# Predicated copies in place of a mask product and fold, row factors in PSUM, and both convolutions ahead of the loop

## The chip, the cores and the metric

The kernel runs on all 8 cores of one Trainium2 chip, one image per core, with the same program and no exchange between cores. The metric is device microseconds of the slowest core, from launch to the last store. The kernel before has 68.67 us as the median of 3 runs (68.64 to 69.27).

## The reference

Each image has 64 channels on a 16 x 16 grid: 256 tokens. Two residual blocks follow each other.

The first is a deformable convolution on the channel-normalised image. A 3 x 3 convolution gives, for 8 channel groups and 9 taps, a row and a column offset and an attention logit; softmax runs over the 9 taps. Each group is then sampled bilinearly at the shifted position of each tap, and the samples are weighted and mixed.

```
off = conv2d(x, w_off, b_off)                  # (B, G, KK, 2, H, W), G = 8, KK = 9
attn = softmax(conv2d(x, w_attn, b_attn), axis=taps)
py = base_y + off[..., 0];  px = base_x + off[..., 1]
samp = bilinear_sample(xg, py, px)             # zero outside the image
x = x + einsum(samp, attn, w_out) + b_out
t = t + sum over the two best experts of gate * (silu(y @ w1) * (y @ w2)) @ w3    # y = layernorm(t)
```

The second block is a mixture of 16 experts per token, of which the two with the highest gate logits count.

## The kernel before

**Layout.** Tokens lie on the 128 partitions, so an image is two tiles (j = 0, 1). A unit is one tile and one tap, 8 samples (groups) per token; there are 18 units, and two units make a group of the main loop (n = 0 to 8).

**Sampling without a gather.** The image rows are covered by 5 windows of 4 rows, three rows apart. For a sample, the hat functions of its 4 row distances and of the 16 column distances are multiplied into 64 weights (`build_weights`, L253: row factor `wrow` times column factor `hcol`). TensorE transposes these weights (`transposes`, L804), ScalarE copies them out of PSUM (`evacuate`, L676), and TensorE multiplies them with all five windows (`window_products`, L820). Each sample then has 8 channels from each of 5 windows, of which one window is right. VectorE multiplies the 640 values of a group with a mask that is the attention share in the right window and zero elsewhere (`pick`, L476), and sums over the windows (`fold`, L489).

**Front of a tile** (`front`, L408). VectorE compares the row position with four limits (`beyond`), counts (`wcount`, the window's number), takes the row in the window (`trow`), its distances to the 4 rows (`hrow`, L427), and the softmax maximum and difference. ScalarE makes the exponentials; `wrow` (L457) is the row hat times the exponential. `front_sums` makes the sums, `chosen` (window number equal to the count) and the reciprocal; GpSimd makes the mask (`pick_mask`, L335). GpSimd also makes the column distances (`col_distances`, L320), and ScalarE turns them into hats (L665, L667).

**Order.** All orders are written out by hand, one list for each engine, with semaphores between them. TensorE: warm-up products (`WARM`, L744), image transposes, `conv_pos(0)`, `conv_xl(0)` (columns and logits), the windows, `conv_pos(1)`, the transposes of unit 0, `conv_xl(1)`, then the loop, in which a group's transposes stand before the window products of the group before it. The weights are built by VectorE (groups 1, 3, 4 and half of 0) and GpSimd (2, 5 to 8 and the other half of 0). Loads go out on SP's queue: `x_tok`, `wp`, `wxl`, the experts' weights; ScalarE's queue takes the positions (`img_c`) and the small constants (`cst`).

**After the loop.** Tile 0's samples are transposed and mixed inside the loop (`tail_transposes`, `tail_conv`, groups 5 to 7), normalised and transposed back; then come eight rounds of four experts: `hidden` on TensorE (L890), Silu on ScalarE, `hid` on VectorE (L596), `expert_out` on TensorE, and the weighted sum on VectorE (L615). Tile 1's tail stands among the first rounds.

**PSUM.** Eight banks: row positions in 0, columns and logits in 1, image and windows in 2 and 3 (later the weight transposes), window products in 4 to 7.

Of the kernel before, what the change touches and what calls it, by code (L numbers as in the profile page):

```python
# [18 lines left out]
U32 = mybir.dt.uint32  # L19
# [29 lines left out]
WARM = (17, 4)  # L49
# [3 lines left out]
COL_PARTS = (((0, 2 * G), (2 * G, 4 * G), (4 * G, SAMPLES)), ((0, 3 * G), (3 * G, 6 * G), (6 * G, SAMPLES)))  # L53
# [24 lines left out]
FRONT = Steps("beyond", "count", "trow", "drow", "px", "amax", "ash", "wrow", "asum", "arec")  # L78
# [4 lines left out]
def block_kernel(nc, x_tokens, w_pos, w_xl, positions, small, w_out, gate, gate_bias, w1, w2, w3, out):  # L83
    with ExitStack() as ctx:
# [45 lines left out]
        trow = sb("trow", [P, TILES, SAMPLES])  # L130
# [5 lines left out]
        aexp = sb("aexp", [P, TILES, KK, G])  # L136
        asum = sb("asum", [P, TILES, G])
        arec = sb("arec", [P, TILES, G])
        chosen = sb("chosen", [P, TILES, SAMPLES, WINS])
        mask = sb("mask", [P, TILES * SAMPLES, WINS])  # L140
# [4 lines left out]
        prod = [sb(f"prod{i}", [P, 2 * G, CG, WINS]) for i in range(2)]  # L145
# [33 lines left out]
        POS_BANK, XL_BANK, IMG_BANK, WIN_BANK = 0, 1, 2, 3  # L179

        TR_BANK, MM_BANK, TAIL_BANK, OUT_BANK = 2, 4, 0, 1
# [34 lines left out]
        s_front = [sem(f"s_front{j}") for j in range(TILES)]  # L216
# [3 lines left out]
        s_arow = sem("s_arow")  # L220
        s_abscol = sem("s_abscol")
        s_hcol = sem("s_hcol")
        s_absrow = sem("s_absrow")
        s_hrow = sem("s_hrow")
        s_chosen = sem("s_chosen")
        s_mask = sem("s_mask")
        s_wgt = [sem(f"s_wgt{n}") for n in range(GROUPS)]
        s_wgt_second = sem("s_wgt_second")
# [4 lines left out]
        s_samp = sem("s_samp")  # L233
# [18 lines left out]

        def build_weights(eng, n, units):  # L253

            first = 2 * n
            lo, hi = G * (units[0] - first), G * (units[-1] + 1 - first)
            shape = [P, hi - lo, ROWS, W]
            s = slice(G * units[0], G * (units[-1] + 1))
            return eng.tensor_tensor(wgt[n % WGT_BUFS][:, lo:hi], wrow[:, s, :].unsqueeze(3).broadcast_to(shape),  # L259
                                     hcol[:, s, :].unsqueeze(2).broadcast_to(shape), ALU.mult)  # L260

        def wait_build(eng, n, units):

            for u in units:
                j, k = divmod(u, KK)
                eng.wait_ge(s_front[j], FRONT["wrow"])
# [26 lines left out]
        def _(pool):  # L293
# [26 lines left out]
            def col_distances(j, part):  # L320
# [3 lines left out]
                pool.wait_ge(s_front[j], FRONT["px"])  # L324
# [5 lines left out]
            def build(n, units):  # L330
                wait_build(pool, n, units)
                follow(P, s_wgt[n] if n else s_wgt_second, 1)
                build_weights(nc.gpsimd, n, units).then_inc(s_wgt[n] if n else s_wgt_second, 1)

            def pick_mask(j):  # L335

                pool.wait_ge(s_chosen, j + 1)
                pool.wait_ge(s_front[j], FRONT["arec"])
                follow(P, s_mask, j + 1)
                nc.gpsimd.tensor_tensor(  # L340
                    mask[:, SAMPLES * j:SAMPLES * (j + 1), :].rearrange("p (k g) v -> p k g v", g=G),
                    chosen[:, j].rearrange("p (k g) v -> p k g v", g=G),
                    arec[:, j].unsqueeze(1).unsqueeze(3).broadcast_to([P, KK, G, WINS]), ALU.mult).then_inc(s_mask, 1)
# [32 lines left out]
        def _(dve):  # L376
# [31 lines left out]
            def front(j):  # L408

                done = s_front[j]  # L410
# [583 lines left out]
```

## Time and profile before

| | us |
|---|---|
| median of 3 runs | 68.67 |
| profiled execution | 69.04 |
| its span on the slowest core, 1 | 66.5 |
| spans of the 8 cores | 63.6 to 66.5 |
| busy: PE, DVE, ACT, POOL | 50.9, 51.8, 28.3, 25.6 |

The span runs from a core's first to its last instruction. Busy times are sums over the whole span, whose stages have different limits, so a high share does not say that an engine sets the time in a given stage. A timeline row gives the start, the time, the engine, the line, the operation with its tiles and sizes, how many instructions are merged, and in brackets how long the engine had been idle and what released it.

### The profile page before, as it was taken

How to read it: one execution, taken by the hardware profiler on the slowest of the kernel's cores; microseconds unless marked ns; L12 is line 12 of the kernel's file. 1: busy time of each engine (PE TensorE's matmuls, PEld its weight loads, DVE VectorE, ACT ScalarE, POOL GpSimd, SP SyncE). 2: the span in 40 equal slices, each digit the busy share in tenths (PEclk: the TensorE clock that was granted, in tenths of full speed). 3: DMA queues.
4: the chain of work that ended last, by engine and by line, in shares of the span. 5: the costliest groups of instructions: out<-in, count | busy, mean ns of one | idle time of the engine just before them, and what ended most of it. 6: DMA issues, size and time to landing. Idle time of an engine off the chain costs nothing.

```text
span 66.5 us, 2016 instructions; the slowest of 8 cores (63.6 to 66.5 us)
## 1 busy us (share of the span) xinstructions
PE 50.9 (76%) x799; PEld 43.5 (65%) x799; DVE 51.8 (78%) x143; ACT 28.3 (43%) x61; POOL 25.6 (38%) x33
## 2 busy tenths in 40 slices
PE   3989096079979990499999999995894899759510
PEld 2756095069678980489888898994683899648400
DVE  4846829999999999930879646699995869999780
ACT  0703008991299887036973734306403133330200
POOL 5183007778969889999800020030003003000000
PEclk9999999975799999856999999999999999999996
DMA  0789899920000000000000000000000000000000
GB/s 0 164 45 298 181 237 191 277 58 0 0 0 0 0 15 0 0 0 0 0 10 0 5 0 0 10 0 0 0 10 0 0 0 0 10 20 0 0 0 20
DMA packets 1552, 2.57 MB, mean 39 GB/s; under 512 B 772, under 2 KB 1160, under 8 KB 1416
## 3 DMA queue, kind: packets, MB, share of 16 engines
q1 hardware_dynamic: 1392, 2.43, 17.1%
q8 instruction: 6, 0.10, 0.7%
q10 hardware_dynamic: 152, 0.02, 0.3%
q14 instruction: 2, 0.02, 0.1%
HBM read 2.39 MB, written 0.07 MB: 37 GB/s over the span
## 4 chain that ended last, share of the span: by engine, by line
DVE 47%; PE 26%; issue 10%; DMA 10%; ACT 2%; SPq 1%; POOL 1%; DVEq 0%
DMA wxl<-in_w_xl 10%; PE banks L831 9%; PE banks L816 7%; DVE samp L491 7%; DVE wgt L259 7%; DVE acc L615 6%; DVE prod L484 5%; DVE hid L596 4%; PE banks L890 3%; DVE hrow L427 3%; DVE wrow L457 3%; PE banks L774 2%; ACT silu L733 2%; PE banks L859 1%; PE banks L904 1%
## 5 line engine op out<-in xcount | busy, mean ns | idle before, releaser
L816 PE MATMUL banks<-ident,wgt 128*128 128x128 f32 x72 | 10.9, 296 | 5.3 <-DVE wgt L259 5.0
L680 ACT ACTIVATE wgt_t<-banks 128x512 f32<-128x512 f32 x18 | 10.6, 594 | 9.5 <-PE banks L816 5.3
L831 PE MATMUL banks<-win,wgt_t 128*64 128x80 f32 x288 | 12.9, 247 | 0.0
L816 PEld LDWEIGHTS banks<-ident,wgt 128*128 128x128 f32 x72 | 8.4, 150 | 6.7 <-DVE wgt L259 5.3
L831 PEld LDWEIGHTS banks<-win,wgt_t 128*64 128x64 f32 x288 | 11.5, 147 | 1.3 <-issue 0.8
L259 POOL TENSOR_TENSOR wgt<-wrow,hcol 128x1024 f32<-128x1024 f32 (+1 forms) x6 | 12.0, 2028 | 0.4 <-DVE wrow L457 0.4
L484 DVE TENSOR_TENSOR prod<-banks,mask 128x640 f32<-128x640 f32 x9 | 7.3, 814 | 4.3 <-PE banks L831 4.3
L733 ACT ACTIVATE silu<-banks 128x512 f32<-128x512 f32 x8 | 4.8, 597 | 11.5 <-PE banks L890 11.5
L890 PE MATMUL banks<-y_ch,w12s 64*128 64x128 f32 x128 | 9.0, 283 | 0.0
L890 PEld LDWEIGHTS banks<-y_ch,w12s 64*128 64x128 f32 x128 | 7.7, 187 | 0.6
L326 POOL TENSOR_TENSOR hcol<-px,cst 128x384 f32<-128x384 f32 (+2 forms) x5 | 5.9, 1193 | 5.5 <-DVE amax L437 4.9
L491 DVE TENSOR_REDUCE samp<-prod 128x128 f32<-128x640 f32 x9 | 7.1, 808 | 0.0
L904 PE MATMUL banks<-w3s,hid 128*64 128x64 f32 x128 | 5.5, 228 | 1.9 <-DVE hid L596 1.9
L904 PEld LDWEIGHTS banks<-w3s,hid 128*64 128x64 f32 x128 | 4.4, 137 | 3.0 <-DVE hid L596 2.6
L596 DVE TENSOR_TENSOR hid<-silu,banks 128x512 f32<-128x512 f32 x8 | 5.4, 680 | 1.2 <-ACT silu L733 1.2
L259 DVE TENSOR_TENSOR wgt<-wrow,hcol 128x1024 f32<-128x1024 f32 (+1 forms) x4 | 6.1, 1525 | 0.0
L615 DVE SCALAR_TENSOR_TENSOR acc<-banks,disp,acc 128x64 f32<-128x64 f32 x28 | 6.0, 274 | 0.0
L348 POOL TENSOR_TENSOR rstd<-var_eps,minus_half 128x1 f32<-128x1 f32 x2 | 1.1, 550 | 12.5 <-DVE var_eps L510 12.5
L665 ACT ACTIVATE hcol<-hcol 128x384 f32<-128x384 f32 (+2 forms) x6 | 3.1, 517 | 4.3 <-DVE hcol L434 4.3
L747 PE MATMUL banks<-warm 128*128 128x256 bf16 x21 | 4.0, 366 | 1.1 <-DVE warm L377 1.1
L354 POOL TENSOR_TENSOR gexp<-euler,gdif 128x1 f32<-128x1 f32 x2 | 1.1, 548 | 8.7 <-DVE gdif L533 8.7
L747 PEld LDWEIGHTS banks<-warm 128*128 128x128 bf16 x21 | 2.7, 135 | 1.9 <-DVE warm L377 1.1
(98 smaller groups left out, 64.7 us busy)
## 6 DMA issues: line engine op xcount, KB each, us to landing
w12s<-in_w SPq DMA_DIRECT2D x2, 512.0 KB, 9.4
w3s<-in_w SPq DMA_DIRECT2D x1, 512.0 KB, 9.5
wxl<-in_w_xl SPq DMA_DIRECT2D x1, 360.0 KB, 6.6
wp<-in_w_pos SPq DMA_DIRECT2D x1, 180.0 KB, 4.5
wo<-in_w_out SPq DMA_DIRECT2D x1, 160.0 KB, 10.1
x_tok<-in_x SPq DMA_DIRECT2D x1, 64.0 KB, 1.9
out_tokens<-result SPq DMA_DIRECT2D x2, 32.0 KB, 1.5
cst<-in_small ACTq DMA_DIRECT2D x1, 20.0 KB, 4.5
```

Source lines behind the costliest of these rows:

```text
L259: return eng.tensor_tensor(wgt[n % WGT_BUFS][:, lo:hi], wrow[:, s, :].unsqueeze(3).broadcast_to(shape), hcol[:, s, :].unsqueeze(2).broadca ...
L484: nc.vector.tensor_tensor(prod[n % 2][:], slots[:, :, 0:CW].rearrange("p s (c v) -> p s c v", v=WINS), mask[:, 2 * G * n:2 * G * (n + 1), ...
L491: nc.vector.tensor_reduce(samp[:, 2 * n:2 * n + 2].rearrange("p u g c -> p (u g c)"), prod[n % 2][:].rearrange("p s c v -> p (s c) v"), AX ...
L596: nc.vector.tensor_tensor(hid[q % 2][:], silu[q % 2][:], banks[:, H2_BANK + q % 2, :], ALU.mult).then_inc(s_hid, 1)
L615: nc.vector.scalar_tensor_tensor(acc[:, j, e % 2], src, disp[:, j, e:e + 1], x1[:, j] if e == 0 else acc[:, j, e % 2], ALU.mult, ALU.add). ...
L680: nc.scalar.activation(wgt_t[u % 3][:], banks[:, TR_BANK + u % 2, :] .rearrange("p (a t) -> p a t", a=PAIRS), ACT.Copy).then_inc(s_ev, 1)
L733: nc.scalar.activation(silu[q % 2][:], banks[:, H1_BANK + q % 2, :], ACT.Silu).then_inc(s_silu, 1)
L747: nc.tensor.matmul(banks[:, MM_BANK, 0:2 * P], warm[:, 0:P], warm[:, 0:2 * P], start=True, stop=True)
L816: last = nc.tensor.transpose(banks[:, TR_BANK + u % 2, P * a:P * (a + 1)], wgt[n % WGT_BUFS][:, g:g + 2].rearrange("p g r w -> p (g r w)") ...
L831: last = nc.tensor.matmul(slots[half, :, 0:CW], wgt_t[u % 3][:, a, half], win[:, a], start=True, stop=True)
L890: last = nc.tensor.matmul(banks[:, bank + q % 2, P * i:P * (i + 1)], w12[rows, e, :], y_ch[rows, j], start=True, stop=True)
L904: last = nc.tensor.matmul(banks[half, EO_BANK + q % 2, C * i:C * (i + 1)], hid[q % 2][:, tokens], w3s[:, QUAD * (q % QUADS) + i, :], start ...
```

## The change

- **Choice of the window.** ScalarE copies window 0's eight channels of each sample into `samp` (`first_window`); VectorE then copies windows 1 to 4 over it, each where the sample lies beyond that window's limit (`copy_predicated` with `beyond` as the mask). `chosen`, `mask`, `pick_mask`, `prod` and `fold` go. The softmax share is multiplied into the row factors (`ashare`), except for units 0 and 1, whose samples GpSimd multiplies afterwards (`first_shares`).
- **PSUM.** `trow`, the exponentials, the shares and the row factors of the groups that VectorE builds lie in PSUM; those of GpSimd's groups (2, 5, 7, 8) stay in SBUF. The positions of the two tiles get a bank each (0, 6), the columns and logits too (1, 7).
- **Row work.** That of tile 0 is done in two parts (chunk a: units 0 and 1; chunk b: the rest); `wrow` in eight pieces. Its two last steps run on ScalarE for chunk b and tile 1.
- **Order.** `conv_xl(1)` follows `conv_pos(1)`, both ahead of all weight transposes; group 0's window products stand before the transposes of units 2 and 3. VectorE builds groups 0, 1, 3, 4 and 6. GpSimd's `build(2)` stands behind `col_distances(1, 0)`. The last of a tile's tail transposes is apart (`tail_last`), and tile 0's stands in bank 0, behind the evacuation of the others.
- **Loads.** `wp` goes first on ScalarE's queue; SP takes `x_tok` and `wxl`, waits for `wxl`, and then issues the others. Warm-up products are 20 and 5 in place of 17 and 4. The windows are copied out by 2 instructions in place of 8.

```diff
-WARM = (17, 4)
+WARM = (20, 5)
-COL_PARTS = (((0, 2 * G), (2 * G, 4 * G), (4 * G, SAMPLES)), ...
+COL_PARTS = (((0, 2 * G), (2 * G, 6 * G), (6 * G, SAMPLES)), ...
+CHUNKS = {"a": (0, 0, 2 * G), "b": (0, 2 * G, SAMPLES), "c": (1, 0, SAMPLES)}
+WROW_PIECES = ((0, 2), (2, 4), (4, 6), (6, 9), (9, 10), (10, 12), (12, 14), (14, 18))
+POOL_GROUPS = (2, 5, 7, 8)
...
+        def row_factors(first, last):
+            if first // 2 in POOL_GROUPS:
+                return wrow[:, G * first:G * last, :]
+            j = first // KK
+            col = ROW_COLS[j] + ROWS * G * (first - WROW_HOME[j])
+            return banks[:, ROW_BANKS[j], col:col + ROWS * G * (last - first)].rearrange("p (s r) -> p s r", r=ROWS)
...
             sp.dma_start(x_tok[:], x_tokens).then_inc(s_x, 16)
-            sp.dma_start(wp[:], w_pos).then_inc(s_wp, 16)
             sp.dma_start(wxl[:], w_xl).then_inc(s_wxl, 16)
+            sp.wait_ge(s_wxl, 16)
             sp.dma_start(w12[0:C], w1).then_inc(s_w1, 16)
...
+            def first_shares():
+                pool.wait_ge(s_pick, WINS - 1)
+                pool.wait_ge(s_soft[0], SOFT["arec"])
+                follow(P, s_share, 1)
+                nc.gpsimd.tensor_tensor(samp[:, 0:2], samp[:, 0:2],
+                                        arec[:, 0].unsqueeze(1).unsqueeze(3).broadcast_to([P, 2, G, CG]),
+                                        ALU.mult).then_inc(s_share, 1)
...
             col_distances(0, 2)
-            build(0, (1,))
-            pick_mask(0)
-            build(2, group_units(2))
             col_distances(1, 0)
+            build(2)
             col_distances(1, 1)
             col_distances(1, 2)
-            pick_mask(1)
-            build(5, group_units(5))
-            build(6, group_units(6))
-            build(7, group_units(7))
-            build(8, group_units(8))
+            build(5)
+            first_shares()
+            build(7)
+            build(8)
...
             def pick(n):
-                dve.wait_ge(s_mm, 2 * n + 2)
-                dve.wait_ge(s_mask, (2 * n + 1) // KK + 1)
...
-                nc.vector.tensor_tensor(
-                    prod[n % 2][:], slots[:, :, 0:CW].rearrange("p s (c v) -> p s c v", v=WINS),
-                    mask[...].unsqueeze(2).broadcast_to([P, 2 * G, CG, WINS]), ALU.mult).then_inc(s_pick, 1)
-            def fold(n):
...
+                dve.wait_ge(s_base, n + 1)
+                from_window = slots[:, :, 0:CW].rearrange("p s (c v) -> p s c v", v=WINS)
+                past = beyond[:].rearrange("p j s v -> p (j s) v").bitcast(U32)
+                for v in range(1, WINS):
+                    if v > 1:
+                        dve.wait_ge(s_pick, (WINS - 1) * n + v - 1)
+                    nc.vector.copy_predicated(
+                        samp[:, 2 * n:2 * n + 2].rearrange("p u g c -> p (u g) c"),
+                        past[:, 2 * G * n:2 * G * (n + 1), v - 1].unsqueeze(2).broadcast_to([P, 2 * G, CG]),
+                        from_window[:, :, :, v]).then_inc(s_pick, 1)
...
+            for step in ("beyond", "count", "trow", "drow", "arow", "hrow"):
+                rows("a", step)
+            rows("b", "beyond")
+            first_columns()
+            soft(0, "amax")
+            soft(0, "ash")
+            for step in ("count", "trow", "drow"):
+                rows("b", step)
             row_weights(0)
             build(0, (0,))
+            build(0, (1,))
+            for step in ("asum", "arec", "ashare"):
+                soft(0, step)
+            row_weights(1)
+            row_weights(2)
             build(1, group_units(1))
+            for step in ("beyond", "count", "trow", "drow"):
+                rows("c", step)
+            row_weights(3)
+            soft(1, "amax")
+            soft(1, "ash")
+            pick(0)
             build(3, group_units(3))
+            for step in ("asum", "arec", "ashare"):
+                soft(1, step)
+            for piece in range(4, len(WROW_PIECES)):
+                row_weights(piece)
+            pick(1)
+            build(4, (8,))
+            build(4, (9,))
+            pick(2)
+            pick(3)
+            build(6, group_units(6))
+            pick(4)
+            pick(5)
+            pick(6)
+            for step in ("x1", "stats", "moments", "eps", "y"):
+                residual_norm(0, step)
+            pick(7)
+            for step in route_steps[:ROUTE["gdif"]]:
+                route(0, step)
+            pick(8)
...
+            act.dma_start(wp[:], w_pos).then_inc(s_wp, 16)
             act.dma_start(img_c[C:C + GRID, :], positions).then_inc(s_grid, 16)
             act.dma_start(cst[:], small).then_inc(s_cst, 16)
...
+            def first_window(n):
+                act.wait_ge(s_mm, 2 * n + 2)
...
+                nc.scalar.activation(samp[:, 2 * n:2 * n + 2].rearrange("p u g c -> p (u g) c"),
+                                     slots[:, :, 0:CW].rearrange("p s (c v) -> p s c v", v=WINS)[:, :, :, 0],
+                                     ACT.Copy).then_inc(s_base, 1)
...
+            abs_columns(0, 0)
             exponentials(0)
+            hat_columns(0, 0)
+            row_weights("b")
+            abs_columns(0, 1)
+            hat_columns(0, 1)
             evacuate(0)
+            copy_windows()
             evacuate(1)
+            copy_centres()
+            abs_columns(0, 2)
+            hat_columns(0, 2)
+            first_window(0)
+            evacuate(2)
+            evacuate(3)
+            row_weights("c")
+            exponentials(1)
+            for n in range(1, GROUPS):
                 if n + 1 < GROUPS:
                     evacuate(2 * n + 2)
                     evacuate(2 * n + 3)
+                first_window(n)
+                if n < 4:
+                    abs_columns(1, n - 1)
+                    hat_columns(1, n - 1)
...
             conv_pos(1)
+            conv_xl(1)
             def transposes(u):
...
                 if u == 1:
-                    pe.wait_ge(s_win, 2 * PAIRS)
+                    pe.wait_ge(s_win, 2)
...
             transposes(0)
-            conv_xl(1)
             transposes(1)
             for n in range(GROUPS):
-                if n + 1 < GROUPS:
+                if 0 < n < GROUPS - 1:
                     transposes(2 * n + 2)
                     transposes(2 * n + 3)
+                if n == 6:
+                    tail_last(0)
+                window_products(n)
+                if n == 0:
+                    transposes(2)
+                    transposes(3)
+                if n == 5:
+                    tail_transposes(0)
                 if n == 6:
                     tail_conv(0)
                 if n == 7:
                     y_transpose(0)
-                window_products(n)
...
```

## Rows read from the trace of the kernel before

**Rows 1.** The cores: span and mean granted TensorE clock.

```profile
core 1: 66.5 us, clock 0.940
...
core 5: 63.6 us, clock 0.993
```

**Rows 2.** The page of core 1, parts 2, 4, 5 and 6, in the page's order.

```profile
PEclk9999999975799999856999999999999999999996
...
DMA wxl<-in_w_xl 10%; PE banks L831 9%; PE banks L816 7%; DVE samp L491 7%; DVE wgt L259 7%; DVE acc L615 6%; DVE prod L484 5%; DVE hid L596 4%; PE banks L890 3%; DVE hrow L427 3%; DVE wrow L457 3%; PE banks L774 2%; ACT silu L733 2%; PE banks L859 1%; PE banks L904 1%
...
L680 ACT ACTIVATE wgt_t<-banks 128x512 f32<-128x512 f32 x18 | 10.6, 594 | 9.5 <-PE banks L816 5.3
...
L484 DVE TENSOR_TENSOR prod<-banks,mask 128x640 f32<-128x640 f32 x9 | 7.3, 814 | 4.3 <-PE banks L831 4.3
...
L491 DVE TENSOR_REDUCE samp<-prod 128x128 f32<-128x640 f32 x9 | 7.1, 808 | 0.0
...
L747 PE MATMUL banks<-warm 128*128 128x256 bf16 x21 | 4.0, 366 | 1.1 <-DVE warm L377 1.1
...
x_tok<-in_x SPq DMA_DIRECT2D x1, 64.0 KB, 1.9
```

**Rows 3.** Timeline of core 1, 6 to 20 us: start, time, engine, line, operation, idle before.

```profile
6.75 0.46 DVE L417 TENSOR_TENSOR beyond<-banks,cst 128x288 f32<-128x288 f32 x1 [0.45 <-PE banks L774]
...
8.25 0.96 PE L774 MATMUL banks<-wxl,img_a 128*64 128x144 f32 x12 [1.54 <-DMA wxl<-in_w_xl]
...
10.37 0.45 DVE L440 SCALAR_TENSOR_TENSOR hrow<-hrow 128x288 f32<-128x288 f32 x1
10.46 2.13 POOL L326 TENSOR_TENSOR hcol<-px,cst 128x256 f32<-128x256 f32 x2 [4.94 <-DVE amax L437]
...
11.56 1.34 DVE L457 SCALAR_TENSOR_TENSOR wrow<-hrow,aexp 128x288 f32<-128x288 f32 x1
...
13.68 0.72 PE L816 MATMUL banks<-ident,wgt 128*128 128x128 f32 x4 [2.66 <-DVE wgt L259]
...
14.97 1.17 DVE L259 TENSOR_TENSOR wgt<-wrow,hcol 128x1024 f32<-128x1024 f32 x1
...
16.78 1.92 POOL L259 TENSOR_TENSOR wgt<-wrow,hcol 128x1024 f32<-128x1024 f32 x1
...
17.29 1.73 DVE L427 TENSOR_TENSOR hrow<-trow,cst 128x288 f32<-128x288 f32 x1
...
19.21 1.33 PE L831 MATMUL banks<-win,wgt_t 128*64 128x80 f32 x32
```

**Rows 4.** Timeline of core 1, 24 to 35 us.

```profile
24.39 8.56 POOL L259 TENSOR_TENSOR wgt<-wrow,hcol 128x1024 f32<-128x1024 f32 x4
...
24.80 2.59 DVE L259 TENSOR_TENSOR wgt<-wrow,hcol 128x1024 f32<-128x1024 f32 x1
...
27.45 1.68 PE L816 MATMUL banks<-ident,wgt 128*128 128x128 f32 x8 [2.35 <-DVE wgt L259]
...
31.33 1.09 PE L816 MATMUL banks<-ident,wgt 128*128 128x128 f32 x8
...
33.61 1.09 PE L816 MATMUL banks<-ident,wgt 128*128 128x128 f32 x8
```

**Rows 5.** Timeline of core 1, 40 to 47 us.

```profile
40.84 0.28 ACT L693 ACTIVATE y_ch<-banks 128x128 f32<-128x128 f32 x1 [1.11 <-PE banks L865]
...
43.57 2.06 PE L890 MATMUL banks<-y_ch,w12s 64*128 64x128 f32 x32
...
46.29 0.68 DVE L596 TENSOR_TENSOR hid<-silu,banks 128x512 f32<-128x512 f32 x1
```

**Rows 6.** Timeline of core 5: first transposes, first window products, first hid.

```profile
12.41 0.66 PE L816 MATMUL banks<-ident,wgt 128*128 128x128 f32 x4 [2.68 <-DVE wgt L259]
...
16.37 1.33 PE L831 MATMUL banks<-win,wgt_t 128*64 128x80 f32 x32
...
43.41 0.68 DVE L596 TENSOR_TENSOR hid<-silu,banks 128x512 f32<-128x512 f32 x1
```

More of the change, by code:

```diff
@@ L77 @@
 NORM = Steps("stats0", "stats1", "moments0", "moments1", "eps", "xn0", "xn1")
-FRONT = Steps("beyond", "count", "trow", "drow", "px", "amax", "ash", "wrow", "asum", "arec")
+ROWS_OF = Steps("beyond", "count", "trow", "drow", "arow", "hrow")
+SOFT = Steps("amax", "ash", "asum", "arec", "ashare")
 NORM2 = Steps("x1", "stats", "moments", "eps", "y")
@@ L215, in block_kernel @@
         s_xl = sem("s_xl")
-        s_front = [sem(f"s_front{j}") for j in range(TILES)]
+        s_rows = {c: sem(f"s_rows_{c}") for c in CHUNKS}
+        s_soft = [sem(f"s_soft{j}") for j in range(TILES)]
+        s_wrow = sem("s_wrow")
+        s_px = sem("s_px")
+        s_base = sem("s_base")
+        s_share = sem("s_share")
         s_aexp = sem("s_aexp")
@@ L328, in col_distances, with build @@
                     col_no.unsqueeze(1).broadcast_to(shape), ALU.subtract).then_inc(s_dcol, 1)
[L330 to L343, printed above, removed]
+            def build(n):
+                wait_build(pool, n, group_units(n))
+                follow(P, s_wgt[n], 1)
+                build_weights(nc.gpsimd, n, group_units(n)).then_inc(s_wgt[n], 1)
+            def first_shares():
[5 more added lines that the diff above has]
+                                        ALU.mult).then_inc(s_share, 1)
             def token_deviation(j):
@@ new lines, in row_weights @@
+            def row_weights(piece):
+                first, last = WROW_PIECES[piece]
+                j = first // KK
+                lo, hi = G * (first - KK * j), G * (last - KK * j)
+                c = "a" if piece == 0 else "b" if j == 0 else "c"
+                dve.wait_ge(s_rows[c], ROWS_OF["hrow"])
+                if piece == 0:
+                    dve.wait_ge(s_aexp, 1)
+                    share = aexp[0]
+                else:
+                    dve.wait_ge(s_soft[j], SOFT["ashare"])
+                    share = ashare
@@ L652, in exponentials, with row_weights @@
             def exponentials(j):
-                act.wait_ge(s_front[j], FRONT["ash"])
-                nc.scalar.activation(aexp[:, j], ash[:, j], ACT.Exp).then_inc(s_aexp, 1)
-            def col_weights(j, part):
+                act.wait_ge(s_soft[j], SOFT["ash"])
+                nc.scalar.activation(aexp[j], ash[:, j], ACT.Exp).then_inc(s_aexp, 1)
+            def row_weights(c):
+                j, lo, hi = CHUNKS[c]
+                done = s_rows[c]
+                act.wait_ge(done, ROWS_OF["drow"])
+                nc.scalar.activation(hrow[:, j, lo:hi], hrow[:, j, lo:hi], ACT.Abs).then_inc(done, 1)
+                act.wait_ge(done, ROWS_OF["arow"])
+                nc.scalar.activation(hrow[:, j, lo:hi], hrow[:, j, lo:hi], ACT.Relu, bias=1.0,
+                                     scale=-1.0).then_inc(done, 1)
@@ L658, in col_weights, with y_first, abs_columns @@
+            def y_first(j):
+                act.wait_ge(s_yt, j + 1)
+                nc.scalar.activation(y_ch[:, j], banks[:, TAIL_BANK, 0:P], ACT.Copy).then_inc(s_ych, 1)
+            def abs_columns(j, part):
                 lo, hi = COL_PARTS[j][part]
@@ L708, in _, with copy_windows @@
-            col_weights(0, 1)
-            col_weights(0, 2)
+            def copy_windows():
+                act.wait_ge(s_winp, 1)
+                act.wait_ge(s_winzero, 1)
+                ps = banks[:, WIN_BANK, 0:WINS * C].rearrange("p (v a e c) -> p e a c v", v=WINS, e=2, c=CG)
+                for e in range(2):
+                    rows = slice(WT_N * e, WT_N * (e + 1))
+                    nc.scalar.activation(win[rows, :, e].rearrange("p a (c v) -> p a c v", v=WINS), ps[rows, e],
+                                         ACT.Copy).then_inc(s_win, 1)
@@ L787, in conv_xl @@
                     pe.wait_ge(s_wxl, 16)
-                else:
-                    pe.wait_ge(s_front[j - 1], FRONT["ash"])
-                conv(j, banks[:, XL_BANK, XL * j:XL * (j + 1)], wxl).then_inc(s_xl, 1)
+                conv(j, banks[:, XL_BANKS[j], 0:XL], wxl).then_inc(s_xl, 1)
             conv_pos(0)
```

301 lines of the change are left out of this document (136 added, 165 removed).

## The prediction

> **What bounds the kernel now.** I read the spans of the cores first, then the page's chain and groups, then the timelines of the slowest core and of the quickest one. The slowest core, 1, spans 66.5 us, the quickest, 5, 63.6 [rows 1]. The chain alternates: the landing of the second convolution's weights (wxl) and DVE's weight builds carry a tenth and 7% of it, and no engine holds it for long [rows 2]. So I go by stages of core 1 and ask in each which wait ends last.
>
> - Start to first transposes, 13.68 us. The convolution for columns and logits of tile 0 waits 1.54 us for wxl, until 8.25 [rows 3]. Then wrow takes 1.34 us. POOL's two distance instructions run from 10.46 to 12.59; 1.34 us is what is left of them, 1.03, and a short rest. The same holds for hrow at 17.29: 1.73 us, until a bit after POOL's build ends at 18.70 [rows 3]. A DVE instruction with two SBUF operands stands until POOL's current instruction is over.
> - First transposes to first window products, 13.68 to 19.21: tile 1's second convolution lies between, and group 1's weights.
> - First window products to the hidden layer, 19.21 to 43.57. PE is the pace: 2.28 us a group, from 31.33 to 33.61. One hole stands out: PE sits 2.35 us until 27.45, because group 4's build, begun at 24.80 beside POOL's builds, took 2.59 us where a free one took 1.17 [rows 3, 4].
> - Hidden layer to the first hid, 43.57 to 46.29 [rows 5]: until then DVE is at the last product and two folds. From there to the end are 20.2 us that the change leaves as they are.
>
> Core 5 shows how much of core 1 is no fixed cost: first transposes at 12.41, products at 16.37, hid at 43.41 [rows 6]. It is ahead by 1.27 us before the first transposes, the late wxl, and by 2.88 at hid. The other 1.6 us are clock: on core 1 the granted clock falls in slices 9 to 11 and 17 to 19 to 5 to 8 tenths, towards the 1.2 GHz level, each time after PE had sat idle 2.66 and 2.35 us [rows 2 to 4].
>
> **The change part by part.** For DVE I use a line through two rows: 288 elements 0.46 us, 1024 elements 1.17 us [rows 3], so 0.18 us plus 0.96 ns an element. For ACT: 128 elements 0.28, 512 elements 0.59 [rows 2, 5], so 0.17 us plus 0.82 ns.
>
> The copies. Product and fold are 0.814 + 0.808 = 1.62 us a group, nine times [rows 2]. Four dependent predicated copies of 128 elements come in their place. No such copy is in the trace. From below: the line at 64 elements, 0.24. From above: the line at twice the elements, should a copy read its target too, 0.43. I take the line at 128, 0.30, as to the nearest operation (PSUM operand and SBUF operand, 288 elements), and 0.02 of hand-off: 1.3 us a group, 2.9 us less of DVE work. The first window goes to ACT: 0.28 us a group, 2.5 us in all. The two mask products of POOL and the two "chosen" instructions vanish.
>
> Row factors in PSUM. Wrow, the row distances and DVE's builds keep one SBUF operand each, so waits like the 0.9 us before wrow, 1.27 before hrow and 1.4 in group 4's build should go. The row for the price: the product with one PSUM operand takes 0.814 us on the mean of nine, builds by POOL beside some of them, so that form does not stand. Against this speaks the Trainium skill, "VectorE: DVE Perf Modes", section "The TRN2 errata": a fixed 120 cycles for a PSUM source against 58 for an SBUF one, an estimated 65 ns more on each of some 20 instructions, 1.3 us; by it the time would be 66.2. The trace does not agree: 288 elements took 0.46 us from PSUM (beyond) and 0.45 from SBUF (the first hrow of 10.37) [rows 3]. I price it at nothing; if the rows mislead, 1.3 us, inside the range.
>
> Start. Wp now travels on ACT's queue beside x, and four more warm-up products of 4.0/21 = 0.19 us each stand on PE [rows 2]. X needs 1.9 us to land; sharing can cost between 0 and a repeat of some of that. I take 0.3 us, bounds 0 and 0.6. Wxl is second on SP, and the later loads wait for it: its 1.54 us wait should go, bounds 0 and 1.54 of gain; I take all, as core 5 waits nothing that shows. The late loads have until 43 us. ACT's queue carries the positions and constants behind wp (rival 3).
>
> Now the stages, on core 1's times at full clock.
>
> 1. Tile 0's positions then are ready at 7.0 (6.75 before, plus 0.3), offsets 20 products later, 0.96 x 20/12 = 1.6: 8.6. Chunk a's six DVE instructions of 64 or 16 elements take 1.5 us of that gap, so splitting is free there. Then beyond of b (0.39), hcol (0.42), px, amax, ash (0.25 each), count, trow and distances of b (0.39, 0.23, 0.39), wrow (0.24) are 2.8, less about 0.07 at each of six independent starts: 11.0. Half a build, 0.67: transposes at **11.8** instead of 13.68.
> 2. The second transposes need bank 3, where the windows stand. Between b's distances (10.7) and the window copies' end ACT has two instructions of 224 elements (0.36), two of 512 (0.59), one evacuation (0.59) and two copies of 160 (0.30): 3.1 us, 13.9. Half a microsecond of transposes and hand-off, and products start at **14.5**, not 19.21. Both convolutions of tile 1 are done at about 11.7, hidden in the same gap.
> 3. From products to the hidden layer PE needs nine groups of 2.28, less 1.0 for transposes already made, and some 2.0 for tile 0's tail: 21.5. The waits that I find by walking the five instruction orders: build 2 on POOL now stands behind the distances of tile 1, which wait for px from ACT at about 15.2; with 1.0 and 1.9 us it ends at 18.3, PE waits 1.5. Build 6 goes to DVE behind pick 3: 0.7. The last transpose shares a bank with the first four and waits for ACT twice, also behind the silu table load: 1.4. Sum 25.1, hidden layer at **39.6**. Before it was 24.4 from products to hidden with the 2.35 hole; so this stage gets no shorter, the gain is made ahead of it.
> 4. Then three routing steps (0.55), pick 8 (1.3) and hand-offs: hid at **41.7** where it was at 46.29, as no folds stand there.
> 5. The last 20.2 us unchanged: 61.9 at full clock. The longest idle stretches of PE become 1.5 us where 2.66 and 2.35 stood before a fall. I keep half of core 1's 1.6 us for clock: span 62.7.
>
> The profiled execution took 69.04 us, 2.54 above its span; 62.7 + 2.54 = 65.2. The median of the runs, 68.67, is 0.37 below that execution, so 64.9; I forecast **65.0**.
>
> **The rivals.**
> 1. Slower: the copies stand for POOL. If a copy counts its target as a second SBUF operand, each pick that meets a POOL build waits as wrow and hrow do now (0.9, 1.27, 1.4 us, mean 1.2). By the walk picks 0, 1, 2, 4 and 5 meet builds 2, 5, 7 and 8, with two such waits in two of the five: seven waits, 8.4 us, less about 3 of DVE idle time between picks: 65.0 + 5.4 = 70.4. It decides from 3.7 us of unhidden waits on, three blocked picks. For it: three forms with two SBUF operands do wait. Against: product with mask in SBUF and data in PSUM never did. Chance 0.09.
> 2. ACT becomes the bound in groups 1 to 3: two evacuations, a first window and two column passes of 384 (0.48 each) are 2.4 us against PE's 2.28; if each ACT hand-off adds 0.2, three groups lose 0.6 each. Time 65.0 + 1.8 = 66.8. For it: PE waits for ACT's evacuations through three buffers. Against: POOL's holes leave slack. Chance 0.15.
> 3. The change doesn't do what it says at the start: constants and positions queue behind wp and land after 7 us, or wxl lands no sooner. That gives back up to the 1.54: 66.5. Against: nothing else large moves before wxl has landed. Chance 0.10.
> 4. The copies cost 0.43 (pick 1.8): DVE becomes the pace after group 3; by the walk 0.7 at build 4, 0.6 at build 6, 0.5 at pick 8: 66.8. Chance 0.10.
> 5. Rivals 2 to 4 together, clock falls as before: 65.0 + 1.8 + 1.5 + 0.8 - 0.5 of overlap = 68.6, no change. Chance 0.08.
>
> The forecast itself has 0.48.
>
> **How the numbers follow.** Low end: no clock lost (-0.8), copies at 0.24 (about -0.5, since most of DVE's gain falls into idle time), no loss at the start (-0.3): 63.4. High end: rivals 2 to 4 singly lie at 66.5 to 66.8, with clock as before 67.6. I say 63.3 to 67.7, leaving out rivals 1 and 5. One per cent is about what a measurement of this kernel can tell from no change, 68.0 to 69.4. Faster: 0.48 + 0.15 + 0.10 + 0.10 = 0.83, less a little of the combined tails, 0.82; same 0.08; slower 0.10.
>
> **What would show each step.** First transposes of core 1 near 11.8, first window products near 14.5, hidden layer near 39.6, the first hid near 41.7. Wxl's convolution right behind that of wp, with no wait for a DMA. The DVE builds at 1.17 us wherever POOL runs. Predicated copies at 0.30 us, alike beside POOL and away from it. A PE hole of 1.5 us ahead of group 2's transposes, released by POOL. Wrong it would be if copies vary with POOL's work (rival 1), if evacuations release PE in groups 1 to 3 (rival 2), or if the first DVE step waits for a DMA (rival 3).

## The result, and the profile of the changed kernel

The changed kernel takes 64.28 us (median of four runs, 64.05 to 64.48), the kernel before, run beside it, 68.97 (68.64 to 69.52). The ratio is 0.931, 95% interval 0.923 to 0.939: 6.9% faster. The forecast was 65.0 in a range of 63.3 to 67.7. A later series gave 64.09 and 0.9325 (0.927 to 0.938). Ratios and intervals leave out executions in which the cores of a die ran longer at a lower clock (and one of 245.2 us, of the kernel with the second convolution moved back); the medians do not, so a ratio is not always the quotient of the two times beside it.

The profiled execution took 64.19 us. Its cores (span, mean granted clock) lie close together, where they were 2.9 us apart [rows 1]:

```profile
core 0: 61.8 us, clock 0.999
...
core 3: 62.1 us, clock 0.973
...
core 7: 61.5 us, clock 0.995
```

The page of core 3, the slowest: granted clock in 40 slices, the chain by engine, the costliest groups (busy us, mean ns, idle before and its releaser), one load.

```profile
PEclk9999999997569999999999999999999999999999
...
PE 43%; DVE 28%; issue 11%; ACT 11%; POOL 4%; POOLq 0%; DVEq 0%; ACTq 0%
...
L522 DVE COPY_PREDICATED samp<-beyond,banks 128x128 f32<-128x128 uint32 x36 | 10.9, 302 | 6.2 <-ACT samp L717 5.3
...
L275 POOL TENSOR_TENSOR wgt<-wrow,hcol 128x1024 f32<-128x1024 f32 x4 | 7.7, 1929 | 5.3 <-ACT hcol L760 5.3
...
L275 DVE TENSOR_TENSOR wgt<-banks,hcol 128x512 f32<-128x512 f32 (+1 forms) x7 | 6.2, 915 | 0.1
...
x_tok<-in_x SPq DMA_DIRECT2D x1, 64.0 KB, 2.8
```

Wxl has left the chain, where it had a tenth [rows 2], and PE carries the largest part now, 43%, with the transposes and products ahead. Where two dips of the clock stood, one is left. The 36 copies cost 302 ns each. DVE's seven builds have a mean of 915 ns and no wait. X lands 2.8 us after its issue, not 1.9.

The stations of the prediction. Before is core 1, as there:

| us | before, core 1 | forecast, full clock | after, core 3 | after, core 0 |
|---|---|---|---|---|
| first comparison of tile 0's positions | 6.75 | 7.0 | 7.63 | 7.86 |
| first transposes | 13.68 | 11.8 | 12.13 | 12.36 |
| first window products | 19.21 | 14.5 | 15.21 | 15.30 |
| hidden layer | 43.57 | 39.6 | 40.06 | 39.71 |
| first hid | 46.29 | 41.7 | 41.89 | 41.54 |
| end of the span | 66.5 | 61.9 (62.7 with clock) | 62.1 | 61.8 |

Timeline of core 3 up to the hidden layer; columns as in [rows 3]:

```profile
3.53 0.35 DVE L398 BATCH_NORM_STATS2 stats<-x_tok 128x6 f32<-128x64 f32 x2 [0.93 <-DMA x_tok<-in_x]
...
7.41 0.91 PE L858 MATMUL banks<-wxl,img_a 128*64 128x144 f32 x12
...
12.13 0.66 PE L897 MATMUL banks<-ident,wgt 128*128 128x128 f32 x4 [0.77 <-DVE wgt L275]
...
14.51 0.76 PE L897 MATMUL banks<-ident,wgt 128*128 128x128 f32 x4 [1.72 <-ACT win L769]
...
15.21 2.40 PE L914 MATMUL banks<-win,wgt_t 128*64 128x80 f32 x32
...
19.28 0.91 PEld L897 LDWEIGHTS banks<-ident,wgt 128*128 128x128 f32 x8 [0.55 <-POOL wgt L275]
...
23.25 1.28 DVE L275 TENSOR_TENSOR wgt<-banks,hcol 128x512 f32<-128x512 f32 x2
...
28.05 3.81 POOL L275 TENSOR_TENSOR wgt<-wrow,hcol 128x1024 f32<-128x1024 f32 x2 [2.51 <-ACT hcol L760]
28.07 1.23 DVE L275 TENSOR_TENSOR wgt<-banks,hcol 128x1024 f32<-128x1024 f32 x1
...
29.21 1.30 DVE L522 COPY_PREDICATED samp<-beyond,banks 128x128 f32<-128x128 uint32 x4
...
29.35 1.09 PE L897 MATMUL banks<-ident,wgt 128*128 128x128 f32 x8 [0.56 <-DVE wgt L275]
...
40.06 2.06 PE L979 MATMUL banks<-y_ch,w12s 64*128 64x128 f32 x32
...
41.89 0.69 DVE L641 TENSOR_TENSOR hid<-silu,banks 128x512 f32<-128x512 f32 x1
```

The wxl convolution follows with no wait, but DVE's first step now waits for x. At 28 us a DVE build takes 1.23 us in the midst of two builds of POOL, where the one of [rows 4] took 2.59. Before the second transposes PE stands 1.72 us; in its first products the granted clock is 0.50, the lower level (1.2 GHz): 2.40 us, where core 0, at 1.00 (2.4 GHz), takes 1.53. The hole of build 2 at 19.28 is what is left of a longer one, as core 0 shows:

```profile
15.30 1.53 PE L914 MATMUL banks<-win,wgt_t 128*64 128x80 f32 x32
...
18.98 1.09 PE L897 MATMUL banks<-ident,wgt 128*128 128x128 f32 x8 [1.13 <-POOL wgt L275]
...
20.01 1.33 PE L914 MATMUL banks<-win,wgt_t 128*64 128x80 f32 x32
```

### The profile page after: what moved, and what is told of

It is laid out like the page before. It is cut to its first block, busy times and chain, and to the rows that moved or that the text cites. A ratio compares the mean times of both kernels' runs of the same rounds, so it can differ in the third digit from the quotient of the medians.

```text
span 62.1 us, 2057 instructions; the slowest of 8 cores (61.5 to 62.1 us)
## 1 busy us (share of the span) xinstructions
PE 50.1 (81%) x803; PEld 42.6 (68%) x803; DVE 45.7 (74%) x173; ACT 30.1 (49%) x67; POOL 17.6 (28%) x30
## 4 chain that ended last, share of the span: by engine, by line
PE 43%; DVE 28%; issue 11%; ACT 11%; POOL 4%; POOLq 0%; DVEq 0%; ACTq 0%
PE banks L914 16%; PE banks L897 13%; DVE acc L660 6%; PE banks L979 5%; DVE hid L641 5%; ACT wgt_t L725 4%; ACT silu L816 3%; DVE wgt L275 2%; DVE samp L522 2%; PE banks L858 1%; PE banks L948 1%; POOL rstd L331 1%; PE banks L993 1%; DVE hrow L443 1%; DVE beyond L431 1%
## 5 line engine op out<-in xcount | busy, mean ns | idle before, releaser
L522 DVE COPY_PREDICATED samp<-beyond,banks 128x128 f32<-128x128 uint32 x36 | 10.9, 302 | 6.2 <-ACT samp L717 5.3
L914 PEld LDWEIGHTS banks<-win,wgt_t 128*64 128x64 f32 x288 | 11.5, 147 | 1.6 <-issue 1.0
L275 POOL TENSOR_TENSOR wgt<-wrow,hcol 128x1024 f32<-128x1024 f32 x4 | 7.7, 1929 | 5.3 <-ACT hcol L760 5.3
L343 POOL TENSOR_TENSOR hcol<-px,cst 128x384 f32<-128x384 f32 (+1 forms) x5 | 4.3, 882 | 7.9 <-ACT px L775 4.3
L275 DVE TENSOR_TENSOR wgt<-banks,hcol 128x512 f32<-128x512 f32 (+1 forms) x7 | 6.2, 915 | 0.1
L831 PE MATMUL banks<-warm 128*128 128x256 bf16 x25 | 4.8, 368 | 1.1 <-DVE warm L390 1.1
L831 PEld LDWEIGHTS banks<-warm 128*128 128x128 bf16 x25 | 3.2, 133 | 2.2 <-DVE warm L390 1.1
L717 ACT ACTIVATE samp<-banks 128x128 f32<-128x128 f32 x9 | 2.5, 278 | 1.6 <-PE banks L914 1.6
```

The costliest lines, as they stand in the source:

```text
L275: return eng.tensor_tensor(wgt[n % WGT_BUFS][:, lo:hi], row_factors(units[0], units[-1] + 1).unsqueeze(3).broadcast_to(shape), hcol[:, s, ...
L343: nc.gpsimd.tensor_tensor(hcol[:, SAMPLES * j + lo:SAMPLES * j + hi, :], px[:, j, lo:hi].unsqueeze(2).broadcast_to(shape), col_no.unsqueez ...
L522: nc.vector.copy_predicated(samp[:, 2 * n:2 * n + 2].rearrange("p u g c -> p (u g) c"), past[:, 2 * G * n:2 * G * (n + 1), v - 1].unsqueez ...
L831: nc.tensor.matmul(banks[:, MM_BANK, 0:2 * P], warm[:, 0:P], warm[:, 0:2 * P], start=True, stop=True)
L914: last = nc.tensor.matmul(slots[half, :, 0:CW], wgt_t[u % 3][:, a, half], win[:, a], start=True, stop=True)
```

## Experiments

Four questions stood after the result. Which part of the change carries the gain: the row factors in PSUM (theory: they end the waits between DVE and POOL; rival: the earlier start of the products does it alone), or the copies? Why was the start later than forecast (theory: x shares the DMA engines with wp; rival: the warm-up products)? Does build 2 on POOL hold the end, or the fallen clock? And is the order of the convolutions worth anything? Each kernel is told as an edit of the changed kernel, except one. Three series were run: the factors and the loads together (before: 68.73), the copies, the convolution and build 2 alone (before: 69.25), and the last four (before: 68.87); across series the ratios compare.

**The factors back in SBUF.**

```diff
-POOL_GROUPS = (2, 5, 7, 8)
+POOL_GROUPS = tuple(range(9))
```

> The changed kernel with the row factors of all groups in SBUF, so that DVE's weight builds have two SBUF operands again. Theory A, such an instruction stands until POOL's current instruction is over: build 0 waits about 0.4 us for the distances, build 3 0.4 to 1.2, builds 4 and 6 up to 1.9 each for POOL's builds 5, 7 and 8; some falls into DVE's idle time; about 66.8 us, with build rows of 2 to 3 us. Theory B, the place of the factors is worth nothing and the waits of before came from something else: 64.3, build rows of 1.2 us.

Measured: 69.05 us, ratio 1.004 (0.996 to 1.012). All of the gain is gone. Timeline of its slowest core, 5:

```profile
13.95 1.23 DVE L275 TENSOR_TENSOR wgt<-wrow,hcol 128x1024 f32<-128x1024 f32 x1
...
14.86 1.53 PE L914 MATMUL banks<-win,wgt_t 128*64 128x80 f32 x32
...
22.91 2.81 DVE L275 TENSOR_TENSOR wgt<-wrow,hcol 128x512 f32<-128x512 f32 x2
...
24.97 0.66 PE L897 MATMUL banks<-ident,wgt 128*128 128x128 f32 x4 [1.79 <-DVE wgt L275]
...
26.78 2.40 PE L914 MATMUL banks<-win,wgt_t 128*64 128x80 f32 x32
...
30.73 4.79 POOL L275 TENSOR_TENSOR wgt<-wrow,hcol 128x1024 f32<-128x1024 f32 x2 [5.55 <-ACT hcol L760]
30.75 2.98 DVE L275 TENSOR_TENSOR wgt<-wrow,hcol 128x1024 f32<-128x1024 f32 x1
...
33.79 1.09 PE L897 MATMUL banks<-ident,wgt 128*128 128x128 f32 x8 [2.26 <-DVE wgt L275]
...
44.60 2.06 PE L979 MATMUL banks<-y_ch,w12s 64*128 64x128 f32 x32 [0.17 <-issue]
```

The products begin at 14.86, no later than in the changed kernel, and 4.3 us sooner than on core 1 before; yet the hidden layer begins at 44.60, where it was 43.57 there [rows 5]. The early start alone is worth nothing here. The loss comes after it: from products to the hidden layer 29.7 us, where the changed kernel takes 24.9 on core 3 and 24.4 on core 0. Two half builds beside POOL take 2.81 where 1.28 stood, a whole one 2.98 where 1.23 stood, and POOL's pair 4.79 where 3.81 stood, so each stands for the other. PE waits 1.79 and 2.26, and after the first wait the clock falls and the products take 2.40 for 1.33. Core 0 of the changed kernel, which also runs its first products at the full clock, goes the same way up to the third products (6.99 us behind the first on both). From there core 5 loses 5.3 us against it: 1.8 in the first wait, 0.6 in the transposes behind it, 1.1 in the products at the lower clock, and 2.26 - 0.56 = 1.7 in the second wait make 5.2. No run had the factors in PSUM in the old order, so what the placement gives by itself is not shown.

"SBUF: two separate sides" on the Trainium skill's page "SBUF — State Buffer" says that GpSimd and a VectorE instruction with two SBUF inputs exclude each other for a whole instruction. These rows agree.

**The copies, twice each.**

```diff
+                    for again in range(2):
+                        if again:
+                            dve.wait_ge(s_twice, (WINS - 1) * n + v)
...
-                        from_window[:, :, :, v]).then_inc(s_pick, 1)
+                            from_window[:, :, :, v]).then_inc(s_pick if again else s_twice, 1)
```

> The changed kernel with every predicated copy done twice, which leaves the values as they are and makes a pick 2.6 us instead of 1.3. Theory A, DVE's idle time before the picks is small and the picks pace the builds behind them: build 4 comes 2.7 us later, build 6 about 4.3, the last pick costs 1.3 more: about 70 us. Theory B, picks hide behind PE and only the last one counts: 65.6. Theory C, copies stand for POOL: rows of copies differ between stretches with POOL work and without; by A and B all are 0.30 us.

Measured: 72.2 us, ratio 1.046 (1.035 to 1.056). The page has the copies at the same price, and PE behind the builds that DVE now reaches later:

```profile
L526 DVE COPY_PREDICATED samp<-beyond,banks 128x128 f32<-128x128 uint32 x72 | 21.7, 302 | 4.5 <-ACT samp L721 2.3
...
26.52 1.25 PE L901 MATMUL banks<-ident,wgt 128*128 128x128 f32 x8 [2.23 <-DVE wgt L276]
```

36 copies more are 10.8 us of DVE and cost some 8, about 2 more than theory A had: a pick of twice the length has little slack. The clock falls twice here, so part of the 8 is clock.

**Product and fold back, in place of the copies.** A constant mask stands for the true one and its making is left out, as are ACT's first windows; the factors stay in PSUM.

```diff
-                for v in range(1, WINS):
...
+                nc.vector.tensor_tensor(
+                    prod[n % 2][:], slots[:, :, 0:CW].rearrange("p s (c v) -> p s c v", v=WINS),
+                    mask[:, 2 * G * n:2 * G * (n + 1), :].unsqueeze(2).broadcast_to([P, 2 * G, CG, WINS]),
+                    ALU.mult).then_inc(s_pick, 1)
+                dve.wait_ge(s_pick, n + 1)
+                nc.vector.tensor_reduce(samp[:, 2 * n:2 * n + 2].rearrange("p u g c -> p (u g c)"),
...
```

> The changed kernel with product and fold (one product of 640 by a mask, one sum over the windows) in place of ScalarE's first-window copies and the predicated copies. The mask is a constant written at the start, so making a mask and choosing the window are left out: the time is a lower bound for this form in the new order. From the products' end to a finished pick it is 1.6 us, with copies 0.28 + 0.05 + 1.31 plus the wake-up of ScalarE, 1.85; on DVE it is 0.25 us a group more. Theory A, the choice by copies has little part in the gain: 64.3 us, 0.5 either way. Theory B, the copies carry much of it, since DVE's sum paces the builds: 9 x 0.25 more and the builds late, 66 or more.

Measured: 64.97 us, ratio 0.942 (0.933 to 0.951), against 0.931 for the changed kernel. Product and fold are 1.64 us a group, the four copies 1.31:

```profile
L526 DVE TENSOR_TENSOR prod<-banks,mask 128x640 f32<-128x640 f32 x9 | 7.4, 822 | 2.6 <-PE banks L920 2.5
...
L531 DVE TENSOR_REDUCE samp<-prod 128x128 f32<-128x640 f32 x9 | 7.4, 820 | 0.3
```

So the copies themselves are worth about 0.7 us of the 4.7 (the intervals of the two ratios overlap), plus what the mask's making would have cost, which stays open. Most of it lies behind the loop: on its slowest core, 4, the hidden layer begins at 40.23 (40.06 on core 3 of the changed kernel), but the first hid 2.51 us later, not 1.83. The eight picks before that, 0.33 us longer each, are hidden. With the factors in SBUF the same copies were part of a kernel no faster than before: the gains do not add up.

**The loads: four orders.** Three edits. Wp behind x on SP, wxl still held alone:

```diff
             sp.dma_start(x_tok[:], x_tokens).then_inc(s_x, 16)
+            sp.dma_start(wp[:], w_pos).then_inc(s_wp, 16)
...
-            act.dma_start(wp[:], w_pos).then_inc(s_wp, 16)
```

> The changed kernel with wp issued on SP's queue again, between x and wxl; the hold of the later loads stays. In the changed kernel x lands about 0.7 us later than before (statistics at 3.5 us on core 3, 2.8 before). Theory A, x shares the DMA engines with wp: x lands near 2.8 again, first transposes near 11.5 instead of 12.1, and wxl still comes in time, so about 63.7 us instead of 64.3. Theory B, the four more warm-up products or something else holds the start: no difference, 64.3. Theory C, wxl lands late because it now queues behind wp: the convolution for columns waits for a DMA and the gain is lost, 64.3 to 65.

All loads as in the kernel before (this edit, and SP's wait for wxl left out):

> The changed kernel with all loads as in the kernel before: x, wp, wxl and the others on SP without a hold, positions and constants on ACT. Theory A, the hold brings wxl in time: x at 2.8 (0.7 gained), but the convolution for columns waits 0 to 1.7 us for wxl, differently by core, and the slowest core sets the time: about 65.0. Theory B, the order of loads is worth nothing or costs: 63.6.

And the kernel before, with the new loads alone (wp on ACT's queue, SP's wait for wxl):

> The kernel before with the loads of the changed one alone (wp first on ACT's queue, wxl second on SP, the others held until wxl has landed). Theory A: the wait for wxl, up to 1.7 us on some cores, goes, and x lands 0.7 us later; the slowest core gains about 0.6: 68.3 us. Theory B, most of the gain of the change lies in the loads: 66 or less. Theory C, loads are worth nothing here: 69.0.

| | us | ratio to before | x statistics begin, range over the cores | wait for wxl, us |
|---|---|---|---|---|
| before | 68.73 | | 2.63 to 2.77, one 3.23 | to 1.54 |
| before, new loads | 68.49 | 1.000 (0.993 to 1.008) | 3.03 to 3.56 | none |
| changed (beside a before of 68.97) | 64.28 | 0.931 (0.923 to 0.939) | 3.00 to 3.57 | none |
| changed, loads as before | 64.10 | 0.936 (0.929 to 0.943) | 2.63 to 3.05 | 0 to 1.29 |
| changed, wp behind x | 63.83 | 0.930 (0.926 to 0.935) | 2.63 to 3.17 | none |

The wait for wxl goes with the new loads, but x comes 0.4 to 0.9 us later on most cores, and by the ratios on neither kernel is a gain left. The warm-up products are the same in the three last rows, so they are not what delays x. Core 3 with wp behind x:

```profile
2.63 0.35 DVE L399 BATCH_NORM_STATS2 stats<-x_tok 128x6 f32<-128x64 f32 x2
...
6.62 0.96 PE L858 MATMUL banks<-wxl,img_a 128*64 128x144 f32 x12
...
11.23 0.66 PE L897 MATMUL banks<-ident,wgt 128*128 128x128 f32 x4 [0.60 <-DVE wgt L275]
```

Both waits are gone, and the first transposes come 0.9 us sooner than on core 3 above (11.5 against 12.1, medians of the cores). In the time it shows little: the ratios are 0.930 and 0.931.

But the rival is not wrong either. On core 4 of the same run x is as early, and PE still stands in the warm-up products:

```profile
2.63 0.35 DVE L399 BATCH_NORM_STATS2 stats<-x_tok 128x6 f32<-128x64 f32 x2
...
5.30 0.63 PE L838 MATMUL banks<-ident,xn 128*128 128x128 f32 x2
...
7.66 0.23 DVE L432 TENSOR_TENSOR beyond<-banks,cst 128x64 f32<-128x64 f32 x1 [0.67 <-PE banks L858]
```

The image transposes begin at 5.30, on core 3 at 4.78, as the 20 products before them took 4.45 us here and 3.88 there. The five after them took 1.10 and 0.71, and the first comparison comes at 7.66, on core 3 at 6.73. In the changed kernel this holds cores 0, 1, 6 and 7 back by 0.35 to 0.69 us, counted from the statistics of x to the first comparison; before, two cores by 0.6. Why the same products take longer on some cores is open.

"Issuing engines are not separate DMA queues", on the Trainium skill's page "DMA: Bandwidth & Descriptors", says that loads issued by different engines run interleaved on the same 16 DMA engines. X landing after 2.2 to 2.8 us beside wp in the changed kernel, and after 1.8 to 2.4 with wp queued behind it, agrees.

**The second convolution back between the transposes.**

```diff
             conv_pos(1)
-            conv_xl(1)
...
             transposes(0)
+            conv_xl(1)
             transposes(1)
```

> The changed kernel with tile 1's second convolution behind the transposes of unit 0, as before, where PE has 1.7 us of idle time until the windows are copied out. Theory A, that convolution is hidden in either place, so having both first gives nothing by itself: 64.3 us within 0.3, and perhaps 0.2 less as the gap is filled and the clock does not fall. Theory B, convolutions first is what brings tile 1's row work forward: 65 or more.

Measured: 64.77 us, ratio 0.939 (0.930 to 0.947). The one core that keeps its clock spans 61.5 us, as in the changed kernel. On the slowest, 2, PE stands longer before the first transposes, and the convolution runs at the lower level (granted clock 0.50 to 0.53):

```profile
12.06 0.66 PE L896 MATMUL banks<-ident,wgt 128*128 128x128 f32 x4 [1.99 <-DVE wgt L275]
12.65 1.68 PE L858 MATMUL banks<-wxl,img_a 128*64 128x144 f32 x12
...
16.23 1.53 PE L913 MATMUL banks<-win,wgt_t 128*64 128x80 f32 x32
```

So the order is worth about 0.5 us (the intervals of the two ratios overlap), by what it does to the clock and not by the work that it hides.

**Build 2 and the clock.** Build 2 ahead of tile 1's distances on POOL:

```diff
-            col_distances(1, 0)
             build(2)
+            col_distances(1, 0)
```

> The changed kernel with POOL's build 2 ahead of the distances of tile 1 instead of behind the first of them. In the changed kernel PE waits for that build 1.1 us on cores at full clock and 0.3 on those whose clock falls. Theory A, this wait is on the path: about 63.6 us. Theory B, the next wait (DVE's or ScalarE's row work of tile 1) takes its place: 64.2.

Measured: 64.25 us, ratio 0.931 (0.923 to 0.939): no gain in the time, but a gain on six cores, which now span 60.8 to 61.3. Core 4 has its second products at 18.72, core 0 of the changed kernel at 20.01. Two cores, 0 and 3, ran the first products with a fallen clock and set the time with 62.2 and 62.1.

The last four, among them the changed kernel once more:

> The changed kernel as it is, for the comparison with the three below: 64.2 to 64.4, first products near 15.3, a clock that falls on some cores while PE stands between the first transposes and the products.

Eight warm-up products between the first and the second transposes:

```diff
             transposes(0)
+            keep_warm(8)
             transposes(1)
```

> Eight warm-up products more on PE between the first transposes and the second, where PE stands about 1.7 us. Theory A, that gap is what lets the clock fall on the cores that set the time: no core runs the first products at the low level, 63.9 to 64.1. Rival B, the clock falls elsewhere, or the full-clock cores are held by POOL's build 2 as long: 64.3. Rival C, the warm-up products stand in the way of the second transposes: 64.5 and more.

Build 2 first, and wp behind x:

> Wp's load behind x on SP, and POOL's build 2 ahead of the distances of tile 1. Theory A, both steps that came out late are on the path one after the other: the start gives 0.45, build 2 gives 0.8 on the cores at full clock: 63.0. If the clock still falls on one core, that core gains only the first: 63.5 to 63.8. Rival B, what one gives the other takes (PE then waits for the windows or for group 4): 63.8, no quicker than the load alone.

And all three edits:

> All three: wp behind x, build 2 first, eight warm-up products between the first transposes and the second. Theory A, start, build 2 and clock are the three things that hold the slowest core: 62.9, spans of 60.3 to 60.8 on all cores. Rival B, the clock falls at another gap or the warm-up products delay the second transposes: 63.6, as without them.

| | us | ratio to before | first products of the cores |
|---|---|---|---|
| changed | 64.09 | 0.9325 (0.927 to 0.938) | 1.53 on four, 1.77 to 2.40 on four |
| warm gap | 63.92 | 0.929 (0.924 to 0.935) | 1.53 on all |
| build 2 first, wp behind x | 63.74 | 0.928 (0.923 to 0.934) | 1.53 on five, 1.81 to 2.40 on three |
| all three | 63.19 | 0.920 (0.915 to 0.925) | 1.53 on all |

The warm gap alone ends the fall of the clock on every core and yet gives 0.17 us, within the intervals, since all cores then stand 1.13 for POOL's build. Build 2 alone ends that hole and gives nothing, since cores with a fallen clock remain. The two bounds stand side by side: a core that keeps its clock waits for POOL, one that loses it loses about as much in its products. Only the three edits together give 0.90 us; of this the warm gap on top of the other two gives 0.55. Build 2 with the warm gap and without the load was not run. Page and timeline of the slowest core of that kernel, 2, one of the two where x is still late (3.06):

```profile
PEclk9999999999999999999999999999999999999999
...
12.09 0.66 PE L897 MATMUL banks<-ident,wgt 128*128 128x128 f32 x4 [0.76 <-DVE wgt L275]
12.58 1.04 PE L831 MATMUL banks<-warm 128*128 128x256 bf16 x8
13.97 1.93 POOL L275 TENSOR_TENSOR wgt<-wrow,hcol 128x1024 f32<-128x1024 f32 x1 [2.17 <-DVE wrow L468]
14.47 0.63 PE L897 MATMUL banks<-ident,wgt 128*128 128x128 f32 x4 [0.85 <-ACT win L769]
15.03 1.53 PE L914 MATMUL banks<-win,wgt_t 128*64 128x80 f32 x32
...
17.92 1.11 PE L897 MATMUL banks<-ident,wgt 128*128 128x128 f32 x8 [0.34 <-ACT wgt_t L725]
```

The span is 61.0 us there, where the warm-up products hold the first comparison back too (7.59; 6.72 on core 3), and 60.2 to 60.7 elsewhere. This version, 63.19 us, beats both kernels.

## Where the prediction held and where it failed

- **The time.** The span came out 0.6 us under the forecast's 62.7. That the median still lies only 0.7 under 65.0 is partly chance: the profiled execution took 2.09 us beyond its span, not 2.54, and its median lay 0.09 above it, not 0.37 below; these two errors cancel.
- **Start: the term failed.** It was 0.3 us with bounds 0 and 0.6; the first comparison came 0.88 later than on core 1 before, 0.87 of it already in the statistics of x. The price of sharing lay outside its bounds. The wait of 1.54 for wxl did go, but "I take all" was too much: with the late x about half was left on this core, and over the cores nothing, as the same loads in the kernel before show. Rival 3 named this side of it, though not x. On four other cores part of the late start is the warm-up products, which the prediction names and gives no term of their own.
- **From the first comparison to the first transposes.** Forecast 4.8 us, measured 4.5: the walk over DVE's instructions held, a little long, and so hid part of the late start.
- **Transposes to products.** Forecast 2.7, measured 3.1 on core 3. ACT's stretch, from b's distances to the window copies, held: forecast 3.2, measured 14.37 - 11.25 = 3.1. On top came a stretch that started 0.22 later against the transposes, and 0.84 for the second transposes and their hand-offs, where 0.6 was allowed.
- **Products to the hidden layer.** 25.1 forecast, 24.9 measured, but by other terms, whose errors cancel by chance. The waits were to be 3.6 us: build 2 gave 0.34 (1.13 at full clock) for 1.5, build 6 0.56 for 0.7, the tail 0.53 for 1.4. Against it stand 1.2 us of fallen clock (2.40 - 1.53 in the products, 0.34 in the transposes) and 22.2 us of plain work for 21.5; core 0, whose clock did not fall, gives the same 22.2.
- **"So this stage gets no shorter, the gain is made ahead of it"** is true of the stations and misleading as a cause. With the factors in SBUF the products begin as early, and the whole gain is lost in this stage. The PSUM placement is what keeps it at 24.9. The prediction priced the waits that it removes from three rows of before (0.9, 1.27, 1.4); what the new order would have suffered without it, 4.8 us by the medians, was not worked out.
- **Price of PSUM: nothing, and that held.** Builds of 512 elements took 0.684 us from PSUM and 0.692 from SBUF before; free builds of 1024 took 1.23 here, 1.17 before, and 1.23 from SBUF in the experiment, so those 0.06 are not PSUM's. The 65 ns a PSUM source that the prediction estimated from the Trainium skill's page "VectorE: DVE Perf Modes", section "The TRN2 errata", do not show.
- **Copies: held.** 302 ns against 0.30, the same on the mean of 72. Rival 1 fell: none of them stood for POOL: the pick at 29.21, in the midst of POOL's builds, took 1.30 for its four. Rival 4 fell with it.
- **Clock: mis-sized.** The forecast kept 0.8 us. On cores with a fallen clock it cost 1.2 in the products and transposes, but POOL's build 2 absorbed most of that: core 0, at the full clock, is 0.4 us quicker in this stage. Kept up on all cores it gives 0.17 alone and 0.55 with the other two edits in.
- **ACT as the bound (rival 2): fell.** In groups 1 to 3 PE's longest wait for an evacuation is 0.34.

## What to carry to other kernels

An operand that is moved to PSUM can be worth nothing by its own duration and everything by what it lets run beside another engine: look for pairs of instructions that each need two SBUF operands on DVE while POOL is working, and price the stand-off in the new order, not in the old one. A load that is moved to another queue still runs beside the others (x came 0.4 to 0.9 us later here), so put a price on the small urgent transfer that it now meets. When two causes bound the same stretch (here POOL's build and the clock after PE's idle time), one experiment alone may show next to no gain (0 and 0.17 us here); take both away before either is dismissed.

## What the runs showed of the hardware that was not expected

- A 64 KB load that went out first on its queue landed after 2.2 to 2.8 us over the cores beside a 180 KB load on another queue, after 1.8 to 2.4 with the same load queued behind it.
- DVE and POOL each wait: POOL's pair of builds took 4.79 us, not 3.81, beside one DVE build with two SBUF operands, which itself took 2.98, not 1.23.
- Identical cores in one execution differ in the clock: in the same kernel four ran the first products at 1.53 us and four at 1.77 to 2.40, after the same idle 1.72 us. With the factors in SBUF that idle time was 1.42 us, and all eight kept 1.53. Eight small matrix products in that idle time kept all eight at 1.53, in both kernels that had them. In the first profile of the changed kernel the four that kept the clock are those whose 20 warm-up products at the start took 4.45 us, against 3.78 to 4.22 on the others; in the second one core with 4.45 lost it as well, so this is no rule.
